# Expert weights in the order their places come free, and cell tables behind the last of them, in a graph and expert network

### What is the reference?

```python
edge_index = jnp.stack([src, dst])
x = x + gnn0(layernorm(x), edge_index, weight, bias)      # normalised adjacency @ (x @ weight) + bias
x = x + moe(layernorm(x))                                 # 64 experts: (silu(x w1) * (x w3)) w2, top 8 of 64
x = x + gnn1(layernorm(x), bases, w_comp, h_bias, ew)     # h_rel = x @ (w_comp . bases); segment sum over the edges
x = x + binned(layernorm(x), W)                           # x @ W[bin of x[:, 0]]
...
weight = jnp.einsum('rb,bio->rio', w_comp, bases)
h_rel = jnp.einsum('ni,rio->rno', x, weight)
msg = h_rel[etype, src] * norm
out = jax.ops.segment_sum(msg, dst, num_segments=n_nodes) + h_bias
```

### What was edited?

SyncE issues the loads of a round in another order: w1 and w3 of a home as soon as its up product is done, w2 of a home behind the w1 and w3 of later homes, where its down product comes later. The load of the window unit's weights follows behind three homes of round 1. GpSimd reads the two cell tables only when the last w2 of the ring has landed, adds them base by base instead of in eight contiguous pieces, and ScalarE waits for each base's sum rather than for all. On VectorE the list of overflow parts moves behind the second unit, the split of the edge coefficients behind the third, and the edge sums on TensorE and VectorE move from the fourth unit to the fifth.

```diff
--- before.py
+++ after.py
@@ -146,7 +146,7 @@
         relh_c = relh.rearrange("r (p c) -> r c p", c=EC)
         keyrow = areg[:, :].rearrange("p (c q) -> p c q", q=P)
         eq = extra[:, 0:EDGES // 2].bitcast(bf16).rearrange("p (c q) -> p c q", q=P)
-        atab = areg[:, 0:T * N * B].rearrange("p (t d b) -> p t d b", t=T, b=B)
+        atab, atab_odd = (to[:, 0:T * N * B].rearrange("p (t d b) -> p t d b", t=T, b=B) for to in (areg, extra))
 
         hT = pa[:, 1537:2561].rearrange("p (k n) -> p k n", k=K)
         adj = pa[:, 2561:3073].rearrange("p (t n) -> p t n", t=T)
@@ -315,31 +315,53 @@
                 for i in range(8):
                     sp.dma_start(tz[:, i * q:(i + 1) * q], zero[:, :]).then_inc(s_zeroed, 16)
 
-            def load_home(r, j, freed):
-
+            def listed(r, j):
 
                 at = r * 4 + (SMALL, 0, 2, SMALL + 2)[j]
-                experts = [bass.ds(sp.value_load(order_i[0:1, bass.ds(at + i, 1)], min_val=0, max_val=E - 1), 1)
-                           for i in range(2)]
+                return [bass.ds(sp.value_load(order_i[0:1, bass.ds(at + i, 1)], min_val=0, max_val=E - 1), 1)
+                        for i in range(2)]
+
+            def next_13(r, j, freed):
+
+                experts = listed(r, j)
                 sp.wait_ge(s_up, freed)
                 load_13(experts, j)
+                return experts
+
+            def next_2(experts, j, freed):
+
                 sp.wait_ge(s_used, freed)
                 load_2(experts, j)
 
             sp.wait_ge(s_order_out, 1)
-            for j in range(HALF):
-                load_home(0, j, j + 1)
+            e = [next_13(0, 0, 1)]
+            for j in range(1, HALF):
+                e.append(next_13(0, j, j + 1))
+                next_2(e[j - 1], j - 1, j)
+            p0, p1, p2 = (round_unit(0, j, early=True).p + 1 for j in range(3))
+            e0 = next_13(1, 0, p0)
+            next_2(e[3], 3, HALF)
+            e1, e2 = next_13(1, 1, p1), next_13(1, 2, p1)
             sp.wait_ge(s_ovtab, 1)
             one = bass.ds(sp.value_load(ov_i[0:1, 0:1], min_val=0, max_val=E - 1), 1)
             sp.dma_start(extra[:, 0:1024], w1[one].rearrange("a (p k) m -> p (a k m)", k=K)).then_inc(s_window, 16)
             sp.dma_start(extra[:, 1024:2048], w3[one].rearrange("a (p k) m -> p (a k m)", k=K)).then_inc(s_window, 16)
             sp.dma_start(extra[:, 2048:3072], w2[one].rearrange("a (p k) m -> p (a k m)", k=MC)).then_inc(s_window, 16)
+            next_2(e0, 0, p0)
+            next_13(1, 3, p2)
+            next_2(e1, 1, p1)
+            next_2(e2, 2, p1)
+            with sp.Fori(2, ROUNDS) as r:
+                p0, p1, p2 = (r * 3 + (PR + 1 - 3 + j + 1) for j in range(3))
+                e0 = next_13(r, 0, p0)
+                next_2(listed(r - 1, 3), 3, r * 3 + (PR + 1 - 6 + 2 + 1))
+                e1, e2 = next_13(r, 1, p1), next_13(r, 2, p1)
+                next_2(e0, 0, p0)
+                next_13(r, 3, p2)
+                next_2(e1, 1, p1)
+                next_2(e2, 2, p1)
+            next_2(listed(ROUNDS - 1, 3), 3, round_unit(ROUNDS - 2, 2).p + 1)
             unit_of_home = (0, 1, 1, 2)
-            for j in range(HALF):
-                load_home(1, j, round_unit(0, unit_of_home[j], early=True).p + 1)
-            with sp.Fori(2, ROUNDS) as r:
-                for j in range(HALF):
-                    load_home(r, j, r * 3 + (PR + 1 - 3 + unit_of_home[j] + 1))
 
             def load_matrix(b):
 
@@ -353,7 +375,7 @@
                 sp.wait_ge(s_up, round_unit(ROUNDS - 1, unit_of_home[b // 2]).p + 1)
                 load_matrix(b)
 
-            sp.wait_ge(s_tabsum, 1)
+            sp.wait_ge(s_tabsum, B)
             nov = sp.value_load(ov_i[0:1, NOVMAX:NOVMAX + 1], min_val=0, max_val=NOVMAX - 1)
             with sp.If(nov > 1):
                 with sp.Fori(1, nov) as v:
@@ -444,22 +466,25 @@
                 for odd in range(2):
                     scatter(i, 2 * i + odd, bass.ds(2 * i + odd, 1), odd)
             pool.wait_ge(s_used, window_unit().p + 1)
+            pool.wait_ge(s_down2[HALF - 1], 32 * (ROUNDS + 1))
             for odd, to in enumerate((areg, extra)):
                 pool.wait_ge(s_scat[odd], 16 * (EC // 2))
                 pool.dma_start(to[:, 0:T * N * B].rearrange("p (t r) -> p t r", t=T),
                                tables[odd][0:CELLS, :].rearrange("(t p d) b -> p t (d b)", t=T, p=P)).then_inc(s_atab, 16)
             pool.wait_ge(s_atab, 32)
-            for t in range(T):
-                for part in range(4):
-                    c = slice((t * 4 + part) * N * B // 4, (t * 4 + part + 1) * N * B // 4)
-                    last = gp.tensor_tensor(areg[:, c], areg[:, c], extra[:, c], ALU.add)
-            last.then_inc(s_tabsum, 1)
-
-            pool.wait_ge(s_ahi, 1)
-            pool.wait_ge(s_tabsum, 1)
-            gp.tensor_tensor(cells(1, 0), atab[:, :, :, 0], cells(0, 0).bitcast(fp32), ALU.subtract).then_inc(s_alo_first, 1)
-            pool.wait_ge(s_ahi, 2)
-            gp.tensor_tensor(cells(1, 1), atab[:, :, :, 1], cells(0, 1).bitcast(fp32), ALU.subtract).then_inc(s_alo_first, 1)
+
+            def add_tables(b):
+
+                gp.tensor_tensor(atab[:, :, :, b], atab[:, :, :, b], atab_odd[:, :, :, b], ALU.add).then_inc(s_tabsum, 1)
+
+            add_tables(0)
+            add_tables(1)
+            for b in range(2):
+                pool.wait_ge(s_tabsum, b + 1)
+                pool.wait_ge(s_ahi, b + 1)
+                gp.tensor_tensor(cells(1, b), atab[:, :, :, b], cells(0, b).bitcast(fp32), ALU.subtract).then_inc(s_alo_first, 1)
+                for c in range(3 * b + 2, 3 * b + 5):
+                    add_tables(c)
 
 
         @block.scalar
@@ -535,6 +560,7 @@
                 sc.copy(hidT, ps[:, 1, 0:MC * P].rearrange("p (m s) -> p m s", m=MC)).then_inc(s_hidT, 1)
 
             def cells_hi(b):
+                act.wait_ge(s_tabsum, b + 1)
                 if b >= 2:
                     act.wait_ge(s_cused, b - 1)
                 sc.copy(cells(0, b), atab[:, :, :, b]).then_inc(s_ahi, 1)
@@ -573,7 +599,6 @@
             matrix_hi(0)
             y_hi(UNITS - 1)
             matrix_hi(1)
-            act.wait_ge(s_tabsum, 1)
             cells_hi(0)
             cells_hi(1)
 
@@ -884,6 +909,8 @@
                 v_.tensor_scalar(ov_d[:, 0:NOVMAX], ident[:, 0:NOVMAX], ov_e[:, 0:1], None, ALU.mult)
                 v_.tensor_scalar(ov_d[:, NOVMAX:], ident[:, 0:NOVMAX], ov_m[:, 0:1], None, ALU.mult).then_inc(s_ovd, 1)
 
+            def coef_thirds():
+
                 dve.wait_ge(s_coef, 1)
                 link(v_.tensor_copy(coef3[:, :, 0, :], coef[:, :, :]))
                 link(v_.tensor_tensor(coef[:, :, :], coef[:, :, :], coef3[:, :, 0, :], ALU.subtract))
@@ -896,13 +923,16 @@
             slot_weights(first_unit(0))
             early = [first_unit(j) for j in range(PR)] + [round_unit(0, j, early=True) for j in range(3)]
             unit(early[0], early[1], early[2], first=True)
+            unit(early[1], early[2], early[3])
             list_windows()
-            unit(early[1], early[2], early[3])
             dve.wait_ge(s_sorted, 2)
             unit(early[2], early[3], early[4])
-            unit(early[3], early[4], early[5], edges=True)
+            coef_thirds()
+            unit(early[3], early[4], early[5])
+            unit(early[4], early[5], early[6], edges=True)
+            dve.wait_ge(s_ovtab, 1)
             early += [window_unit()] + [round_unit(1, j) for j in range(3)] + [round_unit(2, j) for j in range(2)]
-            for i in range(PR, PR + 7):
+            for i in range(PR + 1, PR + 7):
                 unit(early[i], early[i + 1], early[i + 2])
             with dve.Fori(2, ROUNDS - 1) as r:
                 some = [round_unit(r, j) for j in range(3)] + [round_unit(r + 1, j) for j in range(2)]
@@ -1205,8 +1235,8 @@
 
                 pe.wait_ge(s_eq, 1)
                 pe.wait_ge(s_ovd, 2)
-                pe.wait_ge(s_PT, PR - 1)
-                pe.wait_ge(s_gs, PR)
+                pe.wait_ge(s_PT, PR)
+                pe.wait_ge(s_gs, PR + 1)
                 for c in range(EC):
                     for i in range(3):
                         last = mm(ps[:, 5, c * B:(c + 1) * B], eq[:, c, :], coef3[:, c, i, :], start=i == 0, stop=i == 2)
@@ -1263,10 +1293,11 @@
             unit(early[0], None, early[1])
             unit(early[1], early[0], early[2], sort=True)
             unit(early[2], early[1], early[3])
-            unit(early[3], early[2], early[4], edges=True)
+            unit(early[3], early[2], early[4])
+            unit(early[4], early[3], early[5], edges=True)
             pe.wait_ge(s_ovtab, 1)
             early += [window_unit()] + [round_unit(1, j) for j in range(3)] + [round_unit(2, 0)]
-            for i in range(PR, PR + 7):
+            for i in range(PR + 1, PR + 7):
                 unit(early[i], early[i - 1], early[i + 1])
             with pe.Fori(2, ROUNDS - 1) as r:
```

### What did one profiled run look like?

How to read it: one execution, slowest core, us unless ns; L and a number is a source line. 1 busy time by engine, 2 the same in 40 slices (tenths; PEclk the granted TensorE clock), 3 DMA queues, 4 the chain that set the end, 5 groups by cost and what they waited for, 6 DMA issues and landing times.

```text
span 463.7 us, 7588 instructions
## 1 busy us (share of the span) xinstructions
PE 404.3 (87%) x2692; PEld 247.2 (53%) x2693; DVE 198.8 (43%) x542; ACT 120.9 (26%) x181; POOL 122.7 (26%) x213
## 2 busy tenths in 40 slices
PE   1999789799999989949969459969769999989997
PEld 1487755464454444414515134434358888858885
DVE  5954587353232231212312022212845455475773
ACT  1531342212121221201202011112505364512430
POOL 2000329937355545455540610000200000000000
PEclk9997799999999999979989798989979999999999
DMA  8999925797999999999999999999952433100001
GB/s 247 356 409 397 226 66 204 279 366 269 394 399 403 401 399 403 400 401 402 400 404 421 411 410 409 410 409 409 409 222 88 149 128 112 69 0 1 1 1 45
DMA packets 42203, 131.32 MB, mean 283 GB/s; under 512 B 9568, under 2 KB 9568, under 8 KB 41504
## 3 DMA queue, kind: packets, MB, share of 16 engines
q1 hardware_dynamic: 35696, 125.33, 71.2%
q0 software_dynamic: 5440, 4.34, 3.9%
q10 hardware_dynamic: 1040, 1.30, 1.2%
HBM read 126.08 MB, written 4.87 MB: 282 GB/s over the span
## 4 chain that ended last, share of the span: by engine, by line
PE 68%; DMA 14%; DVE 8%; SPq 6%; issue 2%; ACT 1%; ACTq 0%; DVEq 0%
PE ps L1147 16%; DMA ring<-in_L_ffn_w_dram 13%; PE ps L1161 8%; PE ps L1111 7%; PE ps L1109 7%; PE ps L1110 7%; PE ps L1120 4%; PE ps L1171 3%; PE ps L1039 2%; SPq L296 2%; SPq L298 2%; PE ps L1027 2%; PE ps L1016 1%; PE ps L1054 1%; SPq L322 1%
## 5 line engine op out<-in xcount | busy, mean ns | idle before, releaser
L1147 PE MATMUL ps<-ring,pair_arena 128*64 128x512 f32 (+1 forms) x512 | 100.1, 661 | 29.6 <-DMA ring<-in_L_ffn_w_dram 28.8
L1147 PEld LDWEIGHTS ps<-ring,pair_arena 128*64 128x64 f32 (+1 forms) x512 | 28.6, 136 | 88.0 <-issue 79.8
L846 DVE SCALAR_TENSOR_TENSOR pair_arena<-ps,slot_weight,pair_arena 128x256 f32<-128x256 f32 x26 | 12.6, 483 | 127.4 <-ACT pair_arena L529 127.4
L437 POOL DMA_INDIRECT cell_table<-csum_now,idx_now x34 | 53.4, 1570 | 9.0 <-issue 8.5
L1161 PE MATMUL ps<-ring,pair_arena 128*64 128x512 f32 (+1 forms) x256 | 47.9, 598 | 0.0
L529 ACT ACTIVATE pair_arena<-ps 128x256 f32<-128x256 f32 x26 | 10.0, 385 | 144.6 <-PE ps L1147 144.6
L1120 PEld LDWEIGHTS ps<-pair_arena 128*128 128x128 bf16 x624 | 35.9, 115 | 19.5 <-issue 19.5
L1109 PE MATMUL ps<-split_units,split_arena 128*128 128x512 f32 x112 | 43.6, 389 | 0.0
L1110 PE MATMUL ps<-split_units,split_arena 128*128 128x512 f32 x112 | 43.6, 389 | 0.0
L1111 PE MATMUL ps<-split_units,split_arena 128*128 128x512 f32 x112 | 43.6, 389 | 0.0
L1120 PE MATMUL ps<-pair_arena 128*128 128x128 bf16 x624 | 39.7, 220 | 1.3 <-DVE pair_arena L776 1.3
(11 more groups left out here) (258 smaller groups left out, 516.3 us busy)
## 6 DMA issues: line engine op xcount, KB each, us to landing
ring<-in_L_ffn_w_dram SPq DMA_DIRECT2D x192, 512.0 KB, 11.4
ring<-in_L_gnn_bases_dram SPq DMA_DIRECT2D x16, 512.0 KB, 14.4
ring<-in_L_ffn_W_dram SPq DMA_DIRECT2D x16, 512.0 KB, 4.7
cell_table<-zeros SPq DMA_DIRECT2D x16, 256.5 KB, 14.1
areg<-cell_table POOLq DMA_DIRECT2D x1, 2048.0 KB, 12.1
extra<-cell_table POOLq DMA_DIRECT2D x1, 2048.0 KB, 15.5
extra<-in_L_ffn_w_dram SPq DMA_DIRECT2D x3, 512.0 KB, 6.1
pair_arena<-in_L_gnn_weight_dram SPq DMA_DIRECT2D x1, 1024.0 KB, 7.0
```

What stands on the lines that cost most here:

```text
L437: gp.indirect_dma_start(out=tables[odd], out_offset=bass.IndirectOffsetOnAxis(ap=idx_now[:, odd:odd + 1], axis=0), in_=csum_now[:, odd], i ...
L1147: last = mm(ps[rows, 2, :], xg[:, k, rows], w13.rearrange("p (a k m) -> p a k m", a=2, k=K)[:, :, k, :], start=k == 0, stop=k == K - 1)
```

### How long did it take before?

| | before |
|---|---|
| time, median of 3 runs | 464.05 us (463.95 to 464.25) |
| the profiled execution: time, span | 465.46 us, 463.7 us |
| TensorE busy | 404.3 us (87%) |
| VectorE, ScalarE, GpSimd busy | 198.8, 120.9, 122.7 us |
| HBM read and written | 126.08 and 4.87 MB |
| chain that ended last | PE 68%, DMA 14%, DVE 8%, SyncE's queue 6% |
| table loads issued | 239.2 and 243.1 us |
| table sums on GpSimd (8 of 1.26 us) | from 258.7 us |
| loads of the eight bases' matrices issued | 304.7 to 325.0 us |

### What happened to the run time?

Run time went up by 1.6%.

The change made the kernel slower: 472.84 us (470.44 to 473.94) against 464.15 us of the kernel before in the same session, a ratio of 1.016, with a 95% interval of 1.011 to 1.021. The profiled execution took 473.12 us, its span 471.4 us. In all ratios, executions more than 1.5% longer than the fastest of the same kernel are left out.

A forecast was written before the change was run, and what follows sets the result against it. Weight loads were taken to bound the kernel from the routing to the last expert. Tables -10.4, earlier loads -4 and ScalarE's wait +3 sum to -11.4 us, or 452.6; predicted 452.5 us, between 446 and 459.

The forecast's parts named there:

- 14 had been forecast: End of the experts: some 14 us earlier, from the later tables (10.4 us) and earlier loads (about 4 us).
- the weight loads bound the experts: From the routing at about 72 us to the last expert: weight loads bound the kernel, at 402 to 409 GB/s from 174 us.
- moving the tables behind them brings the experts 10.4 us forward: In the saturated stretch: the ring's last loads come 10.4 us earlier once the tables, 4.19 MB at 402 GB/s, wait for them.
- loads start earlier between 72 and 113 us: Between 72 and 113 us: of 11 us of room in the engines a third is used, about 4 us.
- ScalarE gives back about 3 us: Before the base products: waiting for the late tables, ScalarE holds back its copy of the transposed rows by about 3 us.
- The rival that was named: After the experts: tables arrive so late that ScalarE's wait outruns the 14 us gain, about 468 us; chance of slower 0.06.
- the base products stay as they are: Behind the copy of the transposed rows: base products are bound by TensorE and do not change.

### Why was the prediction wrong?

The change was forecast to take 452.5 us (446 to 459), faster by 11.4, and took 472.84, slower by 8.7. The main cause of the slowdown is three waits of TensorE that the change makes: 6.0 us for an operation of VectorE that stands behind a long multiplication of GpSimd, 5.4 us for the weights of the window unit, and 9.5 us more than before for ScalarE's copy of the transposed rows, which stands behind the late tables. With all three taken away (the multiplication cut into 17 pieces, the window unit's load issued first, the cells copied behind the transposed rows) the changed kernel took 445.65 us, 27.2 us less and 4.1% less than the kernel before. Taken away singly they give 10.3, 8.8 and 10.3 us (462.58, 464.09 and 462.55 us), so none of them is the cause alone.

In the profiled executions the last unit of four experts started 2.4 us earlier than before (306.26 instead of 308.65), where 14 had been forecast, and ScalarE's copy cost TensorE 9.5 us, where 3 had been. Together these are 7.1 of the 7.7 us by which the span grew. Step by step:

- That the weight loads bound the experts, and that moving the tables behind them brings the experts 10.4 us forward: right. With the tables' part alone on the kernel before, the last unit of four experts started 10.2 us earlier (298.46 instead of 308.65), and the kernel took 459.92 us instead of 464.58.
- That loads start earlier between 72 and 113 us, because w1 and w3 no longer queue behind a w2 and the edge sums move back, worth 4 us: this step failed, and it is the larger miss. The transfers moved 31.0 MB between 72 and 174 us instead of 36.1, a loss of 12.7 us, which takes back the tables' 10.4; the window unit's wait, below, falls into the same time. The sum counted the order of the loads and the edge sums and said nothing of the list of overflow parts, which the change moves on VectorE as well. At its new place it meets an 8.5 us multiplication of GpSimd: one operation of 0.25 us on VectorE took 8.43 and ended with the multiplication, TensorE waited 6.0 us, the clock fell, and SyncE issued no load between 91.1 and 104.5 us. With the multiplication cut into 17 pieces the operation took 0.60 us, the transfers were back at 36.0 MB, and the kernel took 462.58 us. The Trainium skill, "SBUF — State Buffer", section "Who interferes with whom", says that the two engines share a pair of SBUF ports by an exclusive lock, which the one that issues first holds for its whole instruction; the 8.43 us agree, and so do the 0.60 us.
- Left out altogether: the weights of the window unit. Their load was put behind loads that wait for a unit of ring places (issued at 132.8 us though its list was there at 118.8), and TensorE waited 5.4 us and then ran its next product in 5.84 instead of 3.65 us. With the load issued first the kernel took 464.09 us. The diff showed this order, and the trace before showed when the unit starts (130.58 us).
- That ScalarE gives back about 3 us while it waits for the tables: right mechanism, too small. It was 9.5 us (10.7 of waiting, of which 1.2 are there before as well). The tables take 20 us to land, as they did before, in the middle of the ring (issued from 239.2 us, landed at 258.7); both times they share the engines with other loads, about half of 411 to 417 GB/s each (4.19 MB in 20 us are 210). The Trainium skill, "DMA: Bandwidth & Descriptors", section "Queues, rings and completion order", says that an engine takes packets of its queues in turn; these rates agree with two queues. What the estimate missed is how soon the copy is ready: the new order of the ring lets the experts end closer to the last load. From the tables' issue to the end of the last combine there are 7.3 us (322.05 to 329.34) in the changed kernel, and 12.0 (309.15 to 321.15) with the tables moved alone, where ScalarE's wait was 5.1 us longer than usual. With the cells copied behind the transposed rows the changed kernel took 462.55 us.
- The rival that was named, that ScalarE's wait for the tables outruns the whole gain, is only half of what happened: the wait took 9.5 us, less than the 14 of the gain, and the gain itself was missing.
- That the base products stay as they are: right. From their start to the end are 122.4 us (349.02 to 471.4), before 121.9 (341.76 to 463.7).

Of the gains, more was there than forecast: 20.7 us at the last unit of four with the three waits gone. The tables are 10.4 of them, the earlier start 6.2 (2.5 MB more by 174 us, some of it perhaps a difference between executions). The remaining 4.1 us fit the new order within a round: the unit of four no longer waits behind two homes' w2, four loads of 0.52 MB, 5.2 us at 402 GB/s; this is worked out and was not run by itself. The same terms fit the change as it stands: 10.4 - 12.7 + 4.1 = 1.8 us, where its last unit of four started 2.4 us earlier.

What stays open is how much the early part costs by itself: with the tables read early and the rest as changed the kernel took 481.67 us, but there GpSimd's sums met the layer norm on VectorE, for 9.9 us of their own.

### What carries over to other kernels?

Before an operation is moved on VectorE, look at what GpSimd runs at the new place and how long its single instructions are; a long one there can be cut into pieces, which gave 10.3 us here though the pieces took 11.5 us in all instead of 8.5. When loads are put into the order in which places come free, check every other load that is issued from the same queue, because it inherits the waits ahead of it. And when data are made to come later, move the instruction that consumes them behind whatever else its engine has to do first: the transfer may be free, but an engine that works in order stands still for it.

### What did the runs show of the hardware?

- A VectorE operation can be held for the whole length of a GpSimd instruction that began 0.1 us earlier: 8.43 us instead of 0.25. The kernel before had such a meeting too, where TensorE waited for nothing: two operations that together take 0.48 us elsewhere took 3.44 and ended at 96.76 us, 0.36 behind the multiplication. Operations that read PSUM ran beside the same multiplication at their usual 0.42 to 0.69 us.

```profile
87.87 8.53 POOL L418 TENSOR_TENSOR extra<-extra,before 128x4352 bf16<-128x4352 bf16 x1
...
92.98 0.42 DVE L855 CAST split_arena<-ps 128x256 fp32r<-128x256 f32 x1
93.32 3.44 DVE L776 TENSOR_TENSOR pair_arena<-iota_w,pair_arena 128x128 bf16<-128x128 f32 x2
```

- A chain of small VectorE operations between back to back GpSimd instructions gets one operation through for each of them: with the tables read early and the rest as changed, 1.9 us instead of 0.16 in the layer norm, beside GpSimd's sums of 1.95 to 1.97 us each (5.85 and 5.91 us for three).
- A wait of TensorE costs more than its length: removing waits of 6.0 and 5.4 us gave 10.3 and 8.8 us. Part of that is the clock, which falls with it: behind the first wait the same work took 25.1 us instead of 21.7, behind the second the first product took 5.84 us instead of 3.65. The rest was not traced.
